# Second cross-attention's context work done once for all batches, ahead of its stage

## The chip, the core and the metric

One core of one Trainium2 chip runs the whole program. The metric is the time of the device for one execution, in microseconds (us). Engines are called by the names of the profile: PE (TensorE matmuls; PEld its weight loads), DVE (VectorE), ACT (ScalarE), POOL (GpSimd), SP (SyncE, which here only issues DMAs).

## The reference, cut to what matters

The program is a decoder of two layers over x [64, 128, 128], with a layer norm behind each of six sublayers. The change concerns the fifth sublayer, the second layer's cross-attention over ctx_1024 [64 batches, 77 tokens, 128]. All is float32 but the mask, int32.

```python
def _L1_xattn_ref(features, masks, textual_features, q_masks, Ws, W, w, b, Wcw, bcw, Wcb, bcb):
    txt_proj = jnp.einsum('btd,de->bte', textual_features, Ws)
    feat_proj = jnp.einsum('bfd,de->bfe', features, W)
    h = jnp.tanh(txt_proj[:, None, :, :] + feat_proj[:, :, None, :] + b[None, None, :, :][..., 0, :])
    rho = jnp.einsum('bftd,d->bft', h, w[:, 0])
    qm = q_masks.astype(jnp.float32)
    rho = rho + (1.0 - qm)[:, None, :] * NEG
    att = jax.nn.softmax(rho, axis=-1)
    txt_h = jnp.einsum('bft,btd->bfd', att, textual_features)
    w_s = jnp.tanh(jnp.einsum('bfd,od->bfo', txt_h, Wcw) + bcw)
    b_s = jnp.tanh(jnp.einsum('bfd,od->bfo', txt_h, Wcb) + bcb)
    return w_s * features + b_s
```

textual_features is ctx_1024, an input of the program: txt_proj + b, the products of the context with Wcw and Wcb, and the mask term (1 - qm) * NEG depend on no earlier sublayer.

## The kernel before

The program is a row of blocks, one for each sublayer; a block begins when all engines have ended the one before. x stays in SBUF as x_all. The five engines run their own instruction streams, written in order by hand, and wait for one another by semaphores. Two blocks matter here.

**butterfly_weights** (L825, names b_...) multiplies the butterfly stages of the first layer's FFN into two dense matrices: nine stages on DVE (`stages(dve, ..., "u")`, two rows) and nine on POOL (`"d"`, one row), four products (L887) and two sums (L891) of a stage on DVE and half of that on POOL. SP loads the stages' weights three ahead (L868). PE and ACT only turn and copy the end result. butterfly_ffn (f_...) follows with its loop over 16 groups of 4 batches, at whose end SP loads the constants of the next block.

**attentions_1** (L1073) runs the second layer's self-attention (s_...) and its cross-attention (t_...) as one software pipeline. The helper `rounds` writes the body 12 times plain, then a loop of 13 passes that holds four rounds, then a tail. Round i has four quarters, c = 0 to 3, and in each every engine takes a step for several batches at once: batch i is loaded, i - 1 gets its queries, i - 1 to i - 3 are in the self-attention, and the cross-attention follows with BEHIND = 4: batch i - 4 is loaded and turned, i - 5 projected, i - 6 gets its sums and tanh, i - 7 its scores, i - 8 its softmax, i - 9 its gates and norm. `back(c, k)` gives the batch and the quarter that lies k quarters back.

A round of the cross-attention for one batch, before the change:
- SP (L1207 to L1209) loads the 128 rows of x, the 77 rows of the context (t_cs) and the mask (t_qm, int32, on all partitions).
- PE turns both, L1348 and L1349, in c = 3 of that round. ACT copies them out in c = 0 of the next (L1423 t_xT, L1424 t_cT).
- PE in c = 1: L1318 (features by W), L1319 (context by Ws), L1321 (context by Wcw and Wcb, each spread over 128 columns in t_wc, two matmuls). A float32 matmul is two records.
- ACT in c = 2 copies t_feat, t_txt (with the bias) and t_cw (L1444, L1445, L1448).
- DVE in c = 2 makes the mask term for the batch, L1560 t_m and L1564 t_mk, two TENSOR_SCALARs on 128x77. It is followed by the norm of another batch (L145) and by the sums of chunk 3 (L1476).
- The sums t_args (feature plus projected token, 16 tokens x 128 features on 128 partitions) come in five chunks a batch: DVE makes chunk 0 in c = 0 and chunk 3 in c = 2 (L1476), POOL chunk 1, 2 and 4 in c = 0, 1 and 2 (L1603), behind its normalisation of probabilities s_pn (L1616). POOL's s_pn waits for DVE's reciprocal s_rden (L1503).
- ACT takes tanh of each chunk (L1384), PE reduces it (L1287), DVE copies the scores out (L1496), adds t_mk (L1577), takes the maximum; the gate averages are two custom DVE instructions (L1552, one operand t_ex, the other t_cw), behind the reciprocal L1550, which stands once in each round, in c = 1.

Each quarter of the self-attention goes PE L1237 (queries by the folded weights) to DVE L1489 (copy out) to PE L1250 (scores) to DVE L1510 (maximum), and on to ACT's exponentials (L1375), DVE L1503, POOL L1616, PE L1260 (turn the probabilities), DVE L1517 or ACT L1412 (copy), PE L1272. PE L1242 computes values in c = 0 and 1 and needs the PSUM bank that DVE L1489 has just read.

## Time and profile before

| what | value |
|---|---|
| median of 3 runs | 3737.54 us (3733.49 to 3742.83) |
| profiled execution, its own time | 3745.17 us |
| its span, first to last instruction | 3743.4 us |
| mean granted TensorE clock | 0.928 of full |
| busy in the span: PE, DVE, ACT, POOL | 3187.5, 2748.2, 2184.4, 2033.0 us |
| butterfly_weights, in the trace | about 1137 to 1226 us |
| attentions_1, in the trace | about 1365 to 3178 us |

The profile has one execution. Busy time counts a waiting instruction as busy where the wait is inside it, after it was issued; idle time in front of an instruction is a wait for a semaphore. Times in the rows are us from the span's start.

### The profile page before, as it was taken

The numbers are of one execution on the slowest core, as the hardware profiler recorded it, in microseconds if no ns is written. First come the engines' busy times: TensorE is split into PE (matmuls) and PEld (weight loads), VectorE is DVE, ScalarE is ACT, GpSimd is POOL, SyncE is SP. The second block draws the span as 40 slices with busy tenths as digits, with TensorE's granted clock in tenths as the row PEclk, the third lists the DMA queues.
The fourth block names the chain that finished last, engine by engine and source line by source line (L and its number), as shares of the span: only waits on it lengthen the run. The fifth ranks groups of instructions, "written<-read, shape, count | busy, mean of one in ns | idle before, by whom it ended". The sixth has DMA issues, their size and how long they took to land. (4 is left out here: it accounts for less than half of the span.)

```text
span 3743.4 us, 76826 instructions
## 1 busy us (share of the span) xinstructions
PE 3187.5 (85%) x22146; PEld 2200.0 (59%) x22146; DVE 2748.2 (73%) x5247; ACT 2184.4 (58%) x6314; POOL 2033.0 (54%) x1984
## 2 busy tenths in 40 slices
PE   6999999999780889999889988898988986489993
PEld 3555555555660567666666666666666662467772
DVE  5888888888678446888887988888877888224544
ACT  4666666666570336777667776676766775133331
POOL 4666666766236115655555655555555555276335
PEclk9999999999895889999999999999999996589996
DMA  1100000003113110000000000000000001133332
GB/s 51 41 5 4 5 5 4 5 4 119 34 38 111 40 34 10 8 11 9 8 11 8 10 9 8 11 8 8 10 8 8 11 8 36 30 101 97 83 88 69
DMA packets 140894, 109.67 MB, mean 29 GB/s; under 512 B 23931, under 2 KB 126779, under 8 KB 140347
## 3 DMA queue, kind: packets, MB, share of 16 engines
q1 hardware_dynamic: 129616, 87.66, 8.1%
q0 software_dynamic: 8192, 16.79, 1.5%
q8 instruction: 174, 2.85, 0.3%
q10 hardware_dynamic: 2795, 1.41, 0.2%
q14 instruction: 117, 0.96, 0.1%
...
## 5 line engine op out<-in xcount | busy, mean ns | idle before, releaser
L1384 ACT ACTIVATE t_th<-t_args 128x2048 f32<-128x2048 f32 (+1 forms) x320 | 594.8, 1861 | 252.8 <-DVE t_args L1476 235.3
L1616 POOL TENSOR_TENSOR s_pn<-s_p,s_rden 128x512 f32<-128x512 f32 x256 | 266.1, 1040 | 749.9 <-DVE s_rden L1503 737.8
L1603 POOL TENSOR_TENSOR t_args<-t_feat,t_txt 128x2048 f32<-128x2048 f32 (+1 forms) x192 | 653.8, 3406 | 15.0 <-ACT t_th L1384 15.0
L1476 DVE TENSOR_TENSOR t_args<-t_feat,t_txt 128x2048 f32<-128x2048 f32 x128 | 464.6, 3629 | 6.8 <-issue 4.9
L478 ACT ACTIVATE a_pe<-a_pS,a_nmx 128x128 f32<-128x128 f32 x1024 | 290.7, 366 | 281.2 <-DVE a_nmx L416 280.8
L1375 ACT ACTIVATE s_p<-s_pS,s_nm 128x128 f32<-128x128 f32 x1024 | 364.8, 382 | 12.5 <-DVE s_nm L1510 12.4
L1287 PE MATMUL t_pR<-t_th,t_wz 128*32 128x512 f32 (+1 forms) x2560 | 340.5, 607 | 29.3 <-ACT t_th L1384 28.4
L566 POOL TENSOR_TENSOR a_kr<-a_kT,a_hmask 64x1024 f32<-64x1024 f32 x128 | 277.6, 2169 | 122.9 <-ACT a_kT L506 117.9
L1237 PEld LDWEIGHTS s_pP_<-s_xT,s_wa 128*128 128x128 f32 x2048 | 253.5, 194 | 134.8 <-issue 131.1
L1237 PE MATMUL s_pP_<-s_xT,s_wa 128*128 128x128 f32 x2048 | 289.1, 285 | 28.5 <-issue 26.8
L301 PE MATMUL a_pS<-a_kr,a_ql 128*128 128x512 f32 x512 | 271.5, 612 | 32.4 <-ACT a_pe L478 26.4
L1250 PE MATMUL s_pS<-s_xT,s_tT 128*128 128x128 f32 x2048 | 275.3, 277 | 8.0 <-issue 8.0
L1250 PEld LDWEIGHTS s_pS<-s_xT,s_tT 128*128 128x128 f32 x2048 | 272.6, 194 | 9.6
L1242 PE MATMUL s_pP_<-s_wv,s_xT 128*128 128x512 f32 x256 | 163.2, 724 | 118.2 <-DVE s_tT L1489 118.2
L305 PE MATMUL a_pU<-a_kr,a_qu 128*128 128x512 f32 x512 | 262.4, 594 | 0.0
L411 DVE COPY_PREDICATED a_pS<-a_beside,a_bs 128x512 f32<-128x512 uint32 x256 | 242.1, 946 | 24.6 <-issue 3.0
L1489 DVE COPY s_tT<-s_pP_ 128x512 f32<-128x512 f32 x256 | 175.2, 684 | 115.8 <-PE s_pP_ L1237 113.8
L1375 ACT ACTIVATION_READ_ACCUMULATOR s_p<-s_pS,s_nm 128x1 f32 x1024 | 226.7, 221 | 0.0
L2002 DVE TENSOR_TENSOR e_h<-e_sg,e_pU 128x344 f32<-128x344 f32 x160 | 81.8, 511 | 166.5 <-PE e_pU L1833 159.9
L1510 DVE TENSOR_REDUCE s_nm<-s_pS 128x4 f32<-128x512 f32 x256 | 171.5, 670 | 41.7 <-PE s_pS L1250 41.7
L406 DVE COPY_PREDICATED a_pS<-a_above,a_pU 128x512 f32<-128x512 uint32 x256 | 177.3, 693 | 33.6 <-PE a_pU L305 31.8
L1883 ACT ACTIVATE e_sg<-e_pG 128x344 f32<-128x344 f32 x160 | 73.1, 457 | 218.9 <-PE e_pG L1829 218.0
...
## 6 DMA issues: line engine op xcount, KB each, us to landing
...
```

The source lines that it names most:

```text
L301: nc.tensor.matmul(pS[c % 2][:], ql[par][:, g, :], kr[par][:, c * 512:(c + 1) * 512], start=True, stop=True)
L305: nc.tensor.matmul(pU[:], qu[par][:, g, :], kr[par][:, c * 512:(c + 1) * 512], start=True, stop=True).then_inc(s_su, 1)
L478: last = nc.scalar.activation(pe_[c][:, j * S:(j + 1) * S], pS[c % 2][:, j * S:(j + 1) * S], ACT.Exp, bias=nmx[c][:, j:j + 1])
L566: nc.gpsimd.tensor_tensor(heads(kr[par][r, g * 1024:(g + 1) * 1024], 8), spread(kT[par][r, :], 8, 1), spread(hmask[r, :], S, 2), ALU.mult) ...
L1237: last = nc.tensor.matmul(pP[:, j * S:(j + 1) * S], wa[:, HQ * c + j, :], xT[q][:], start=True, stop=True)
L1250: last = nc.tensor.matmul(pS[c % 2][:, j * S:(j + 1) * S], tT[c % 2][:, j * S:(j + 1) * S], xT[par][:], start=False, stop=True, skip_group ...
L1287: last = nc.tensor.matmul(pR[32 * j:32 * j + 32, 0:w * S], wz[:, 31 - r:63 - r], th[TH[k]][:, b0:b0 + w, :].rearrange("p t f -> p (t f)"), ...
L1375: last = nc.scalar.activation(p[c][:, j * S:(j + 1) * S], pS[c % 2][:, j * S:(j + 1) * S], ACT.Exp, bias=nm[c % 2][:, j:j + 1], accum_out= ...
L1384: nc.scalar.activation(th[TH[k]][:, 0:nt, :], args[BUFFER[k][0]][:, 0:nt, :], ACT.Tanh).then_inc(c_th, 1)
L1476: nc.vector.tensor_tensor(args[BUFFER[k][0]][:, 0:nt, :], spread(feat[par][:], nt, 1), spread(txt[par][:, t0:t0 + nt], S, 2), ALU.add).the ...
L1603: nc.gpsimd.tensor_tensor(args[BUFFER[k][0]][:, 0:nt, :], spread(feat[par][:], nt, 1), spread(txt[par][:, t0:t0 + nt], S, 2), ALU.add).the ...
L1616: nc.gpsimd.tensor_tensor(heads(pn[cc % 2][:], HQ), heads(p[cc][:], HQ), spread(rden[cc][:], S, 2), ALU.mult).then_inc(s_pn, 1)
```

## The change

The context projection with its bias, the two gate columns and the mask term of all 64 batches are computed in butterfly_weights and kept in two DRAM tensors: t_txt_all [128, 64, 77], and t_row_all [64, 3, 77] with mask term, Wcw column and Wcb column. The 4928 context rows go in ten chunks of up to 512: ACT issues the loads, PE turns them (four transposes), ACT copies them out, PE multiplies by Ws (one 512-column matmul) and by the two columns (a matmul with 2 output rows), ACT copies both and issues the store of the projection. DVE makes the mask term with two instructions on 64x77 ahead of its nine stages and waits for the mask's load first; SP stores the three rows after its weight loads.

In attentions_1 SP loads of batch i - 4 only the rows of x, and one round later for batch i - 5 its txt tile (128 partitions x 77) and its three rows spread on 128 partitions (t_terms, four buffers of each). PE loses L1349, L1319 and L1321, ACT loses L1424, L1445 and L1448, DVE loses L1560 and L1564, and the sums wait for the load in place of ACT's copy. SP waits at its start until POOL has zeroed t_terms, and four constants (t_ws, t_b, t_wcol twice) and DVE's spreading of t_wcol are gone. The diff, cut to its core (in butterfly_weights the stage counter n is also renamed e):

```diff
@@ -822,7 +822,14 @@
...
-def butterfly_weights(nc, sem, ident, A, w1, b1, w2, b2):
+def context_scratch(nc, n):
+
+    txt_all = nc.dram_tensor("t_txt_all", [D, n, T2], F32)
+    row_all = nc.dram_tensor("t_row_all", [n, 3, T2], F32)
+    return txt_all, row_all
+
+
+def butterfly_weights(nc, sem, n, ident, A, w1, b1, w2, b2, context):
 
 
...
+        CHUNK = [(t0, min(512, tokens - t0)) for t0 in range(0, tokens, 512)]
+        wt, wcol, tb = sb("b_ws", [D, D]), sb("b_wcol", [D, 2]), sb("b_tb", [D, 1])
+        cs = [sb(f"b_cs{k}", [128, 4, D]) for k in range(3)]
+        cT, txt = ([sb(f"b_{m}{k}", [D, 512]) for k in range(2)] for m in ("cT", "txt"))
+        cw = sb("b_cw", [2, n, T2])
+        shown, not_shown, hidden = sb("b_shown", [n, T2], I32), sb("b_not_shown", [n, T2]), sb("b_hidden", [n, T2])
+        pC, pG = ([ctx.enter_context(nc.psum_tensor(f"b_{m}{k}", [128, 512], F32)) for k in range(2)] for m in ("pC", "pG"))
+        pW = ctx.enter_context(nc.psum_tensor("b_pW", [128, 512], F32))
...
+            sp.wait_ge(s_hid, 1)
+            sp.dma_start(row_all[:, 0, :], hidden[:]).then_inc(s_kept, 16)
+            sp.wait_ge(s_cw, len(CHUNK))
+            for k in range(2):
+                sp.dma_start(row_all[:, k + 1, :], cw[k:k + 1, :, :]).then_inc(s_kept, 16)
+            sp.wait_ge(s_kept, 48)
...
+            dve.wait_ge(s_shown, 16)
+            nc.vector.tensor_scalar(not_shown[:], shown[:], -1.0, 1.0, ALU.mult, ALU.add).then_inc(s_not, 1)
+            dve.wait_ge(s_not, 1)
+            nc.vector.tensor_scalar(hidden[:], not_shown[:], HIDDEN, None, ALU.mult).then_inc(s_hid, 1)
...
+            for r in range(0, nt, 128):
+                w = min(128, nt - r)
+                last = nc.tensor.transpose(pC[j % 2][:, r:r + w], cs[j % 3][0:w, r // 128, :], ident[0:w, 0:w])
+            last.then_inc(s_cp_, 1)
...
+            nc.tensor.matmul(pG[j % 2][:, 0:nt], wt[:], cT[j % 2][:, 0:nt], start=True, stop=True).then_inc(s_gp, 1)
+            if j >= 1:
+                pe.wait_ge(s_cw, j)
+            nc.tensor.matmul(pW[0:2, 0:nt], wcol[:], cT[j % 2][:, 0:nt], start=True, stop=True).then_inc(s_wp, 1)
...
+            act.dma_start(shown[:], A["mask_BxS2_ik0"]).then_inc(s_shown, 16)
+            for j in range(3):
+                load_context(act, j)
...
+                    t0, nt = CHUNK[j]
+                    act.wait_ge(s_cp_, j + 1)
+                    if j >= 2:
+                        act.wait_ge(s_wp, j - 1)
+                    nc.scalar.copy(cT[j % 2][:, 0:nt], pC[j % 2][:, 0:nt]).then_inc(s_cT, 1)
+                    if 3 <= j + 2 < len(CHUNK):
+                        load_context(act, j + 2)
+                if j >= 1:
+                    t0, nt = CHUNK[j - 1]
+                    act.wait_ge(s_gp, j)
+                    if j >= 3:
+                        act.wait_ge(s_tk[(j - 1) % 2], 16 * ((j - 1) // 2))
+                    nc.scalar.activation(txt[(j - 1) % 2][:, 0:nt], pG[(j - 1) % 2][:, 0:nt], ACT.Identity, bias=tb[:]).then_inc(s_txt, 1)
+                    act.wait_ge(s_wp, j)
+                    nc.scalar.copy(cw[:].rearrange("k b t -> k (b t)")[:, t0:t0 + nt], pW[0:2, 0:nt]).then_inc(s_cw, 1)
+                    act.wait_ge(s_txt, j)
+                    act.dma_start(flat[:, t0:t0 + nt], txt[(j - 1) % 2][:, 0:nt]).then_inc(s_tk[(j - 1) % 2], 16)
...
-        rows, cs, qm = pair("t_xs", [S, D]), pair("t_cs", [T2, D]), pair("t_qm", [S, T2P], I32)
-        rowsT, cT = pair("t_xT", [D, S]), pair("t_cT", [D, 128])
-        feat, txt = pair("t_feat", [D, S]), pair("t_txt", [D, T2P])
-        cw, mk = ([sb(f"t_{m}{k}", [S, *w]) for k in range(4)] for m, w in (("cw", (2, 128)), ("mk", (T2P,))))
+        rows, rowsT, feat = pair("t_xs", [S, D]), pair("t_xT", [D, S]), pair("t_feat", [D, S])
+        txt = [sb(f"t_txt{k}", [D, T2P]) for k in range(4)]
+        terms = [sb(f"t_terms{k}", [S, 3, T2P]) for k in range(4)]
...
+            sp.wait_ge(c_zero, 5)
...
-                    if awaited(t - 1):
-                        sp.wait_ge(c_m1, t - 1)
                     sp.dma_start(rows[par][:], x_all[:, bass.ds(t, 1), :].rearrange("s b d -> s (b d)")).then_inc(c_x[par], 16)
-                    sp.dma_start(cs[par][:], A["ctx_1024"][bass.ds(t, 1), :, :].rearrange("b t d -> (b t) d")).then_inc(c_x[par], 16)
-                    sp.dma_start(qm[par][:, 0:T2], A["mask_BxS2_ik0"][bass.ds(t, 1), :].broadcast_to([S, T2])).then_inc(c_x[par], 16)
-            rounds(sp, n, BEHIND, body, PEEL_1)
+                if on(BEHIND + 1):
+                    t = i - BEHIND - 1
+                    in_registers(sp, 2 * (t - 3), 3 * (t - 3))
+                    if awaited(2 * (t - 3)):
+                        sp.wait_ge(c_acc, 2 * (t - 3))
+                    if awaited(3 * (t - 3)):
+                        sp.wait_ge(c_sump, 3 * (t - 3))
+                    if awaited(2 * (t - 3)):
+                        sp.wait_ge(c_sumd, 2 * (t - 3))
+                    sp.dma_start(txt[(u + 3) % 4][:, 0:T2], txt_all[:, bass.ds(t, 1), :].rearrange("d b t -> d (b t)")).then_inc(c_t[q], 16)
+                    sp.dma_start(terms[(u + 3) % 4][:, :, 0:T2], row_all[bass.ds(t, 1), :, :].broadcast_to([S, 3, T2])).then_inc(c_t[q], 16)
+            rounds(sp, n, BEHIND + 1, body, PEEL_1)
...
-                        pe.wait_ge(c_cT, t + 1)
-                        nc.tensor.matmul(pN[:, 0:128], wf[:], rowsT[q][:], start=True, stop=True)
-                        nc.tensor.matmul(pN[:, 128:256], wt[:], cT[q][:], start=True, stop=True)
-                        for k in range(2):
-                            last = nc.tensor.matmul(pN[:, 128 * (k + 2):128 * (k + 3)], wc[:, k, :], cT[q][:], start=True, stop=True)
-                        last.then_inc(c_fg, 1)
+                        pe.wait_ge(c_xT, t + 1)
+                        nc.tensor.matmul(pN[:, 128:256], wf[:], rowsT[q][:], start=True, stop=True).then_inc(c_fg, 1)
...
-                        pe.wait_ge(c_x[par], landed(t, par) * 3)
+                        pe.wait_ge(c_x[par], landed(t, par))
                         if awaited(t):
-                            pe.wait_ge(c_cw, t)
-                        nc.tensor.transpose(pN[:, 0:S], rows[par][:], ident[:])
-                        nc.tensor.transpose(pN[:, S:S + T2], cs[par][:], ident[0:T2, 0:T2]).then_inc(c_xp, 1)
+                            pe.wait_ge(c_feat, t)
+                        nc.tensor.transpose(pN[:, 0:S], rows[par][:], ident[:]).then_inc(c_xp, 1)
...
-                        nc.scalar.copy(cT[q][:, 0:T2], pN[:, S:S + T2]).then_inc(c_cT, 1)
...
-                        nc.scalar.copy(feat[q][:], pN[:, 0:128]).then_inc(c_feat, 1)
-                        nc.scalar.activation(txt[q][:], pN[:, 128:128 + T2P], ACT.Identity, bias=b[:]).then_inc(c_txt, 1)
-                        if awaited(2 * (t - 3)):
-                            act.wait_ge(c_acc, 2 * (t - 3))
-                        nc.scalar.copy(cw[(u + 3) % 4][:], pN[:, 256:512].rearrange("p (k t) -> p k t", k=2)).then_inc(c_cw, 1)
+                        nc.scalar.copy(feat[q][:], pN[:, 128:256]).then_inc(c_feat, 1)
...
-                dve.wait_ge(c_txt, t + 1)
+                terms_loaded(dve, t, par)
                 buffer_free(dve, t, k)
                 nc.vector.tensor_tensor(args[BUFFER[k][0]][:, 0:nt, :], spread(feat[par][:], nt, 1),
-                                        spread(txt[par][:, t0:t0 + nt], S, 2), ALU.add).then_inc(c_sumd, 1)
+                                        spread(txt[ring][:, t0:t0 + nt], S, 2), ALU.add).then_inc(c_sumd, 1)
...
-                            nc.vector.tensor_tensor_reduce(scr[par][:, k, :], ex[par][:], cw[u][:, k, 0:T2], 1.0, 0.0, ALU.mult,
+                            nc.vector.tensor_tensor_reduce(scr[par][:, k, :], ex[par][:], terms[u][:, k + 1, 0:T2], 1.0, 0.0, ALU.mult,
...
-                    if c == 2 and on(BEHIND + 1):
-
-                        t = i - BEHIND - 1
-                        dve.wait_ge(c_x[q], landed(t, q) * 3)
-                        if awaited(t - 1):
-                            dve.wait_ge(c_mk, t - 1)
-                        nc.vector.tensor_scalar(m1[q][:, 0:T2], qm[q][:, 0:T2], -1.0, 1.0, ALU.mult, ALU.add).then_inc(c_m1, 1)
-                        dve.wait_ge(c_m1, t + 1)
-                        if awaited(t - 3):
-                            dve.wait_ge(c_rho, t - 3)
-                        nc.vector.tensor_scalar(mk[(u + 3) % 4][:, 0:T2], m1[q][:, 0:T2], HIDDEN, None, ALU.mult).then_inc(c_mk, 1)
```

On DVE in the loop, quarter c = 2, before: x_all<-t_z is the norm of batch i - 9, t_args the sums of chunk 3.

```order
L1510 TENSOR_REDUCE s_nm<-s_pS 128x4
L1557 ISA
L1560 TENSOR_SCALAR t_m<-t_qm 128x77
L1564 TENSOR_SCALAR t_mk<-t_m 128x77
L145 TENSOR_SCALAR x_all<-t_z,t_mv,t_rstd 128x128
L1185 REGISTER_ALU
L1476 TENSOR_TENSOR t_args<-t_feat,t_txt 128x2048
```

The same place after the change:

```order
L1594 RECIPROCAL s_rden<-s_den 128x4
L1601 TENSOR_REDUCE s_nm<-s_pS 128x4
L145 TENSOR_SCALAR x_all<-t_z,t_mv,t_rstd 128x128
L1280 REGISTER_ALU
L1567 TENSOR_TENSOR t_args<-t_feat,t_txt 128x2048
```

The norm now stands directly behind the maximum s_nm, where t_m stood, and the sums behind it.

On PE in the loop, quarter c = 1, before: t_pN is the bank of the projections, s_pT_ the turned probabilities.

```order
L1242 MATMUL s_pP_<-s_wv,s_xT 128x512
L1317 REGISTER_ALU
L1318 MATMUL t_pN<-t_xT,t_w 128x128
L1319 MATMUL t_pN<-t_cT,t_ws 128x128
L1321 MATMUL t_pN<-t_cT,t_wc 128x128 x2
L1255 REGISTER_ALU
L1260 MATMUL s_pT_<-ident,s_pn 128x128 x4
L1272 MATMUL s_pY_<-s_pT,s_v 64x128 x4
```

The same place after the change:

```order
L1347 MATMUL s_pP_<-s_wv,s_xT 128x512
L1422 REGISTER_ALU
L1423 MATMUL t_pN<-t_xT,t_w 128x128
L1360 REGISTER_ALU
L1365 MATMUL s_pT_<-ident,s_pn 128x128 x4
L1377 MATMUL s_pY_<-s_pT,s_v 64x128 x4
```

The turn of the probabilities stands one matmul behind the values s_pP_ in place of four.

## Rows read from the trace of the kernel before

**Rows 1.** Stretch by stretch: us, busy us (instructions) of PE, PEld, DVE, ACT, POOL, clock, DMA, GB/s.

```profile
1640.00:1860.00 220.00, 197.63 (x1541) 141.65 (x1543) 180.07 (x281) 155.90 (x417) 123.71 (x88) 0.95 0.04 9
```

**Rows 2.** Groups of instructions, 1640 to 3040 us: line, operation, count | busy us, mean ns.

```profile
L1564 DVE TENSOR_SCALAR t_mk<-t_m 128x77 f32<-128x77 f32 x50 | 144.7, 2893 | 1.7
```

**Rows 3.** Timeline, quarter c = 2 of a round: start us, us, engine, line, operation [idle before].

```profile
2204.90 1.04 POOL L1616 TENSOR_TENSOR s_pn<-s_p,s_rden 128x512 f32<-128x512 f32 x1 [1.31 <-DVE s_rden L1503]
2205.24 0.76 DVE L1560 TENSOR_SCALAR t_m<-t_qm 128x77 f32<-128x77 int32 x1
2205.90 2.97 POOL L1603 TENSOR_TENSOR t_args<-t_feat,t_txt 128x1664 f32<-128x1664 f32 x1
2206.03 2.89 DVE L1564 TENSOR_SCALAR t_mk<-t_m 128x77 f32<-128x77 f32 x1
...
2209.10 2.28 DVE L1476 TENSOR_TENSOR t_args<-t_feat,t_txt 128x2048 f32<-128x2048 f32 x1
```

**Rows 4.** Timeline, quarters c = 0 and 1 behind it: DVE, POOL and PE.

```profile
2217.17 3.61 POOL L1603 TENSOR_TENSOR t_args<-t_feat,t_txt 128x2048 f32<-128x2048 f32 x1
2217.74 5.18 DVE L1476 TENSOR_TENSOR t_args<-t_feat,t_txt 128x2048 f32<-128x2048 f32 x1 [0.38 <-issue]
2223.58 1.13 PE L1242 MATMUL s_pP_<-s_wv,s_xT 128*128 128x512 f32 x2 [1.92 <-DVE s_tT L1489]
2224.76 0.39 PE L1319 MATMUL t_pN<-t_cT,t_ws 128*128 128x128 f32 x2
2225.43 0.60 PE L1260 MATMUL s_pT_<-ident,s_pn 128*128 128x128 f32 x4
2226.13 3.61 POOL L1603 TENSOR_TENSOR t_args<-t_feat,t_txt 128x2048 f32<-128x2048 f32 x1
2226.68 3.15 DVE L145 TENSOR_SCALAR x_all<-s_y,s_mv,s_rstd 128x128 f32 x1
```

**Rows 5.** Timeline of a later tail round: a gate average of DVE beside POOL's sums.

```profile
3134.43 3.71 POOL L1603 TENSOR_TENSOR t_args<-t_feat,t_txt 128x2048 f32<-128x2048 f32 x1 [5.74 <-ACT t_th L1384]
...
3137.22 1.02 DVE L1552 CUSTOM_DVE_ANT_0 t_scr<-t_ex,t_cw 128x77 f32<-128x77 f32 x1
```

**Rows 6.** Timeline: DVE's reciprocal L1550, once a round; starts of six rounds.

```profile
1540.65 0.15 DVE L1550 RECIPROCAL t_rden<-t_den 128x1 f32<-128x1 f32 x1
...
1955.81 0.15 DVE L1550 RECIPROCAL t_rden<-t_den 128x1 f32<-128x1 f32 x1
...
1983.00 0.15 DVE L1550 RECIPROCAL t_rden<-t_den 128x1 f32<-128x1 f32 x1
...
2203.59 0.15 DVE L1550 RECIPROCAL t_rden<-t_den 128x1 f32<-128x1 f32 x1
...
2229.75 0.15 DVE L1550 RECIPROCAL t_rden<-t_den 128x1 f32<-128x1 f32 x1
...
3064.93 0.15 DVE L1550 RECIPROCAL t_rden<-t_den 128x1 f32<-128x1 f32 x1
```

**Rows 7.** Timeline of a long round: DVE waits for PE; PE's values behind its idle time.

```profile
1967.72 0.69 DVE L1489 COPY s_tT<-s_pP_ 128x512 f32<-128x512 f32 x1 [0.80 <-PE s_pP_ L1237]
...
1976.83 1.89 PE L1242 MATMUL s_pP_<-s_wv,s_xT 128*128 128x512 f32 x2 [2.11 <-DVE s_tT L1489]
```

**Rows 8.** Stretch table as in group 1: one microsecond behind that idle time.

```profile
1978.00:1979.00 1.00, 1.00 (x4) 0.49 (x3) 0.04 (x1) 0.45 (x2) 0.92 (x3) 0.50 0.00 0
```

**Rows 9.** Timeline where the loop goes back: DVE's first copy of the new pass.

```profile
2161.07 0.69 DVE L1489 COPY s_tT<-s_pP_ 128x512 f32<-128x512 f32 x1 [3.33 <-PE s_pP_ L1237]
```

**Rows 10.** Timeline: the loads of SP in a round, behind DVE's L145 of c = 1.

```profile
2204.48 0.39 SPq L1208 DMA_DIRECT2D t_cs<-in_ctx  x1
2205.07 0.35 SPq L1209 DMA_DIRECT2D t_qm<-in_mask_BxS_ik  x1
```

**Rows 11.** Stretch table and timeline: butterfly_weights, and DVE's first product there.

```profile
1130.00:1240.00 110.00, 12.37 (x39) 7.41 (x38) 80.15 (x68) 6.63 (x10) 54.94 (x35) 0.52 0.31 104
1145.80 3.82 DVE L887 TENSOR_TENSOR b_tu<-b_u,b_wu 128x512 f32<-128x512 f32 x4 [8.52 <-DMA b_wu<-in_L_ffn_up_weights]
```

More of the change, by code:

```diff
@@ L923, in _, with butterfly_ffn @@
+            for k in range(2):
+                act.wait_ge(s_tk[k], 16 * ((len(CHUNK) + 1 - k) // 2))
             act.wait_ge(s_t, 2)
             nc.scalar.copy(w2[:], p2[:].rearrange("p (c d) -> p c d", c=4)).then_inc(s_b2, 1)
-def butterfly_ffn(nc, sem, n, x_all, ident, A, ahead):
+def butterfly_ffn(nc, sem, n, x_all, ident, A, ahead, context):
     G = 4
@@ L939, in butterfly_ffn @@
         w2, b2 = sb("f_w2", [128, C, D]), sb("f_b2", [128, D])
-        butterfly_weights(nc, sem, ident, A, w1, b1, w2, b2)
+        butterfly_weights(nc, sem, n, ident, A, w1, b1, w2, b2, context)
         xs = [sb(f"f_xs{k}", [S, G, D]) for k in range(2)]
@@ L1064, in attentions_1_weights, with attentions_1 @@
         (wv[:], A["s_wvT"]), (wo[:], A["L1_attn_w_o"].rearrange("(m p) d -> p m d", p=128)), (hide[:], A["hide"]),
-        (wt[:], A["L1_xattn_Ws"]), (wf[:], A["L1_xattn_W"]), (wcol_w[:], A["L1_xattn_w"]),
-        (b[:], A["L1_xattn_b"].rearrange("o d -> d o")),
-        (wcol[:, 0, :], A["L1_xattn_Wcw"].rearrange("o d -> d o")),
-        (wcol[:, 1, :], A["L1_xattn_Wcb"].rearrange("o d -> d o")),
+        (wf[:], A["L1_xattn_W"]), (wcol_w[:], A["L1_xattn_w"]),
         (bc[:, 0:1], A["L1_xattn_bcw"].unsqueeze(0).broadcast_to([S, 1])),
         (bc[:, 1:2], A["L1_xattn_bcb"].unsqueeze(0).broadcast_to([S, 1])))
-def attentions_1(nc, sem, n, x_all, ident, A, weights, ahead):
+def attentions_1(nc, sem, n, x_all, ident, A, weights, ahead, context):
     HQ = 4
@@ L1106, in bank @@
             return ctx.enter_context(nc.psum_tensor(name, [128, 512], F32))
-        wqk, wv, wo, hide, wt, wf, wcol, wcol_w, b, bc = weights
+        wqk, wv, wo, hide, wf, wcol_w, bc = weights
+        txt_all, row_all = context
         wa = sb("s_wa", [D, H, D])
```

125 lines of the change are left out of this document (80 added, 45 removed).

## Prediction

> **What bounds the kernel now.** I read the stretch table first, then the timeline of single rounds of attentions_1, engine beside engine, then the starts of DVE's L1550, which mark the rounds.
>
> In the loop PE is busy for 198 of 220 us, DVE for 180, ACT for 156, POOL for 124, at a mean granted clock of 0.95 [rows 1]. Two engines look like a bound, and the busy time of DVE holds something that is no work: t_mk, a product on 128x77, takes 2.89 us on average [rows 2]. In the timeline it starts at 2206.03 and ends at 2208.92, and POOL's t_args (2205.90 + 2.97) ends at 2208.87 [rows 3]. So t_mk waits for POOL, inside the instruction. DVE's sums do the same in c = 0: 5.18 us beside POOL's 3.61, against 2.28 us without a neighbour [rows 3, 4]; so does the norm L145 (3.15 us, to 2229.83, with POOL's sums ending at 2229.74) [rows 4]. DVE and POOL take turns, and whoever comes second waits for the whole other instruction. Only DVE's 2.28 and the 10.2 us of POOL's three chunks a round are real.
>
> The rounds have kinds. From 1540.65 to 3064.93 there are 55 [rows 6]. By the distance of the L1550 starts, 15 are short, like 2203.59 to 2229.75 (26.16 us); 28 are long, like 1955.81 to 1983.00 (27.19) [rows 6]; 12 close a pass of the loop, and on them falls the rest, (1524.3 - 15 x 26.16 - 28 x 27.19) / 12 = 30.9 us each. In short rounds the circle is DVE and POOL taking turns: DVE is never far behind POOL's last sums. In long rounds DVE also waits for PE, 0.80 us at L1489 [rows 7]: PE came out of 2.11 us of idle time with L1242 at 1.89 us where the short round has 1.13 [rows 4, 7], and a microsecond later the granted clock is 0.50, the lower of its two levels, 1.2 GHz [rows 8]. From there to the next c = 0 PE is late. Where the loop goes back DVE waits 3.33 us for PE [rows 9]. So 40 of 55 rounds are set by PE's stream from L1242 (c = 1) to L1489 (c = 0), 15 by DVE and POOL.
>
> **The mask term leaves DVE.** By busy time t_mk alone is 2.89 us a round, 185 us in 64. That isn't what goes. Behind t_mk stand the norm of t_z and the sums of chunk 3. In the new order the norm stands where t_m stood: it will come while s_pn runs, wait for its end as t_m does (0.76 us, to 2206.00) and get in ahead of POOL's sums. Then DVE's sums come at about 2206.0, POOL's own have begun at 2205.90, and they wait as t_mk did. In c = 0 sums that waited end 2.14 us behind POOL's (2217.74 + 5.18 against 2217.17 + 3.61) [rows 4]. Here that is 2208.87 + 2.14 = 2211.01; today they end at 2209.10 + 2.28 = 2211.38 [rows 3]. **Gain 0.37 us**, on the path of a short round. The stall keeps its length and changes its owner.
>
> The Trainium skill (SBUF — State Buffer, "SBUF: two separate sides") states the same as a rule: DVE instructions with two SBUF inputs and GpSimd instructions share an exclusive lock, and the one that starts first holds it for its whole length. By that rule the 2.89 us pass to the next such instruction; by the busy time they would be gone. Rows 3 and 4 agree with the rule. The sums above stand without it.
>
> **PE loses L1319 and L1321 in c = 1.** They take 2225.43 - 2224.76 = 0.67 us between the features' product and the turn of the probabilities [rows 4]. They lie on PE's stream, so a round set by PE gains **0.67 us**; L1349 (77 columns in c = 3) I leave at nothing. The ends: nothing beyond 0.37 if PE then waits for someone else, and 27.19 - 26.16 + 0.37 = 1.40 in a long round that turns into a short one. I take 0.67, since DVE's own wait there is 0.80 and stays above zero. The half clock lasts as long as before, whatever stands in it, so I don't count these matmuls at half speed.
>
> In a short round the same 0.67 makes DVE's L1517 and the norm L145 earlier: 2226.68 becomes 2226.01, 0.12 us ahead of POOL's 2226.13 [rows 4]. If the norm gets in first, its 3.15 us go, but the gate averages L1552 stand behind it, and one of them took 1.02 us, to 3138.24, beside POOL's sums that ended at 3138.14 [rows 5]. So the wait passes on again. I count nothing; a few tenths are in the range.
>
> **ACT** loses three copies a round. In c = 0 and 2 it waits for DVE's sums anyway, so nothing.
>
> **The loads.** The rows of x stay. Context and mask (issued at 2204.48 and 2205.07 [rows 10]) become txt and terms, one round later, some three times the pieces on SP's queue. The sums that need them start in c = 0 of the next round, 2217.17 [rows 4] against 2205, so there are 12 us for a transfer that takes a few. What is queued behind on SP is s_xs, not needed before c = 0 either. Nothing; if it were late, the sums on both engines would show it. SP's new wait for the zeroing at the start is hidden by PE's folding of the weights.
>
> **Butterfly_weights.** DVE is busy 80 of 110 us, PE 12, ACT 7 [rows 11]. A chunk costs PE two 512-column products of at most 1.89 us each [rows 7] and four turns of about half that in all, 6 us; ten chunks 60 us at most, beside the 80 us that DVE is busy there. So the projection is hidden. Exposed are the start, where DVE waits 8.52 us for the first weights [rows 11] while now the mask, four constants and three context chunks (0.8 MB) share the DMA engines, and two small instructions. Ends: 0 and 5 us (half of that wait again); I take **1.5 us lost**, since the first butterfly weights are issued by another engine at the same time and lie mostly ahead.
>
> **The sum.** Short: 15 x 0.37 = 5.6. Long: 28 x 0.67 = 18.8. Loop ends: 12 x 0.67 = 8.0. The nine other rounds, where the pipeline fills and drains, 3. Less 1.5. That is 34 us. The profiled execution took 3745.2, so 3711; the median was 3737.5, 7.7 us below it, so **3703.5 us**.
>
> **Rivals.**
> 1. *Every round becomes short.* With 0.67 us of slack PE's slow stretch no longer reaches DVE. Then 28 x 1.40 + 15 x 0.37 + 12 x 1.1 + 3 - 1.5 = 59 us: 3678. For it: the long rounds differ by only 1.03 us. Against: DVE waits 0.80 at L1489 alone and elsewhere too.
> 2. *The turns of DVE and POOL flip.* DVE's sums in c = 2 come some 0.1 us behind POOL's, in c = 0 they come 0.57 behind [rows 4]. If they got in first, another 0.5 to 1.3 us a round would go: 3703 - 55 x 0.9 = 3654. Against: a margin of the same sign in each round.
> 3. *The stall really goes:* 3.3 us of every round, t_m with it, 3737 - 200 = 3537. Against it rows 4 and 5, and PE, which holds 40 rounds anyway.
> 4. *Nothing to see:* PE's gain is lost to other waits, or the short rounds turn long. 15 x 0.36 lost leaves 21 us less the 5 of the butterfly; with half of PE's gain lost it is about 3730.
> 5. *Slower: a second slow stretch of PE's clock.* The removed work leaves PE idle for longer ahead of L1242 in c = 0. If the clock drops there too, each drop costs what it costs in c = 1, 1.03 us a round. In all 55 rounds that is 57 us, against 34 gained: 3760. It decides from 33 rounds on. For it: the clock did drop after 2.11 us of idle time and not after 1.92 [rows 4, 7]. Against: in c = 0 the idle time would be under 1 us.
> 6. *The change doesn't do what it says:* the loads land late and the sums wait for them. Against it the 12 us above.
>
> **How the numbers follow.** Forecast, 3690 to 3716, 0.55. Rival 1: 0.15. Rival 2: 0.07. Rival 3: 0.03. Rival 4: 0.12. Rivals 5 and 6: 0.08. Above and below 0.3% (11 us), about what a measurement of this kernel can tell from no change, this gives faster 0.82, same 0.10, slower 0.08; a part of rival 4 still counts as faster. The range that leaves out rivals 3, 5, 6 and the ends of 2 and 4 is 3662 to 3730.
>
> **What would show it.** In c = 2 DVE's sums should take about 5.1 us, not 2.28, and the norm 0.3 to 0.8; if the sums stay near 2.3 there and t_mk is gone, rival 2 or 3 is true. Busy time of DVE should fall by 20 to 30 us, not by 200. PE's L1260 of c = 1 should follow L1242 by one matmul, and DVE's wait at L1489 in long rounds should shrink but stay. L1550 starts: short rounds 25.8, long ones 26.5. A granted clock near 0.5 in c = 0 would speak for rival 5. In butterfly_weights DVE should still be the last to end, within 2 us of today's length. What would make me wrong first is the share of long rounds, since PE's idle time sets it and the rows don't tell what sets the clock.

## The result and the profile after

| | before | after |
|---|---|---|
| median, same session | 3735.51 us (3728.07 to 3742.83) | 3650.04 us (3646.31 to 3650.66) |
| ratio | | 0.9769, 95% interval 0.9748 to 0.979 |
| span of the profiled execution | 3743.4 us | 3648.9 us |

The kernel became 85 us faster, two and a half times the 34 us of the forecast, and below its range. The page of after: span; busy time of the engines (share of the span); one group (busy us, mean ns of one | idle time before).

```profile
span 3648.9 us, 75780 instructions
PE 3130.1 (86%) x21777; PEld 2121.6 (58%) x21777; DVE 2814.2 (77%) x5119; ACT 2163.2 (59%) x6152; POOL 2042.0 (56%) x1982
L1567 DVE TENSOR_TENSOR t_args<-t_feat,t_txt 128x2048 f32<-128x2048 f32 x128 | 647.4, 5058 | 4.3 <-issue 1.1
```

DVE is busy for 66 us longer, in a kernel that is 94 us shorter, though its t_mk ([rows 2], 2893 ns each) is gone. The same sums were L1476 before, with a mean of 3629 ns. Now the timeline of after, quarter c = 1 and then c = 2, where [rows 3, 4] are the rows of before (L1567 was L1476, L1681 was L1603, L1643 was L1552):

```profile
2266.00 0.34 DVE L145 TENSOR_SCALAR x_all<-s_y,s_mv,s_rstd 128x128 f32 x1
2266.13 3.68 POOL L1681 TENSOR_TENSOR t_args<-t_feat,t_txt 128x2048 f32<-128x2048 f32 x1
2266.33 3.57 DVE L1643 CUSTOM_DVE_ANT_0 t_scr<-t_ex,t_terms 128x77 f32<-128x77 f32 x1
...
2271.26 0.78 DVE L145 TENSOR_SCALAR x_all<-t_z,t_mv,t_rstd 128x128 f32 x1
2271.91 2.97 POOL L1681 TENSOR_TENSOR t_args<-t_feat,t_txt 128x1664 f32<-128x1664 f32 x1
2271.96 5.07 DVE L1567 TENSOR_TENSOR t_args<-t_feat,t_txt 128x2048 f32<-128x2048 f32 x1
```

The mask stall didn't go, it changed its owner: the norm takes 0.78 us, and the sums start 0.05 us behind POOL's and take 5.07 us, as foreseen (5.1). In c = 1 the norm of s_y now gets in 0.13 us ahead of POOL, and the gate average behind it waits 3.57 us in its place.

Where the time went is read from POOL's last sums of a batch, 128x1664, which come once a round. (L1550, now L1641, no longer marks rounds evenly, since the instruction ahead of it waits in some rounds and not in others.) The same 55 rounds, first and last start, of before and then of after:

```profile
1517.15 2.97 POOL L1603 TENSOR_TENSOR t_args<-t_feat,t_txt 128x1664 f32<-128x1664 f32 x1
...
3040.27 2.97 POOL L1603 TENSOR_TENSOR t_args<-t_feat,t_txt 128x1664 f32<-128x1664 f32 x1
```

```profile
1516.05 5.01 POOL L1681 TENSOR_TENSOR t_args<-t_feat,t_txt 128x1664 f32<-128x1664 f32 x1
...
2948.79 2.97 POOL L1681 TENSOR_TENSOR t_args<-t_feat,t_txt 128x1664 f32<-128x1664 f32 x1
```

They take 1523.1 us before and 1432.7 after: 90.4 of the 94.5 us. The 12 rounds that close a pass of the loop fell from 367.7 us (30.64 each) to 316.6 (26.38), which is 51 us where the forecast had 8. The other 43 fell from 1155.4 to 1116.2, 39 us where it had 15 x 0.37 + 28 x 0.67 = 24. So most of what was missed is at the loop-back. The timeline of DVE there, last instruction of a pass and first of the next, before and after:

```profile
1714.39 0.23 DVE L1580 TENSOR_REDUCE t_nmx<-t_rho 128x1 f32<-128x77 f32 x1
1718.03 0.69 DVE L1489 COPY s_tT<-s_pP_ 128x512 f32<-128x512 f32 x1 [3.41 <-PE s_pP_ L1237]
```

```profile
1704.98 0.23 DVE L1660 TENSOR_REDUCE t_nmx<-t_rho 128x1 f32<-128x77 f32 x1
1705.60 0.69 DVE L1580 COPY s_tT<-s_pP_ 128x512 f32<-128x512 f32 x1 [0.39 <-PE s_pS L1355]
```

3.41 us of idle time became 0.39. [rows 9] showed the same wait (3.33 us) and put it down to PE. What else differs there is in the table of DMA queues, 1560 to 2990 us (packets, MB, share of 16 engines), of before and then of after:

```profile
q8 instruction: 114, 1.87, 0.5%
q14 instruction: 66, 0.54, 0.1%
```

```profile
q14 instruction: 69, 0.57, 0.1%
q8 instruction: 11, 0.18, 0.1%
```

These queues bring instructions. q8 moved 114 packets of 16 KB in some 13 passes and now moves 11. PE stands still at the loop-back as well, in each of the 12:

```profile
1716.28 1.15 PE L1237 MATMUL s_pP_<-s_xT,s_wa 128*128 128x128 f32 x8 [2.27 <-issue]
```

"Issue" is time in which the engine waits for nothing that the profile shows. So the first theory was: PE's code was loaded anew in each pass, and no longer is, since its loop body lost 56 of some 1690 instructions.

### The profile page after: what moved, and what is told of

The parts are those of the page before. It is cut to its first block and busy times, and to the rows that moved or that the text cites. A ratio compares the mean times of both kernels' runs of the same rounds, so it can differ in the third digit from the quotient of the medians.

```text
span 3648.9 us, 75780 instructions
## 1 busy us (share of the span) xinstructions
PE 3130.1 (86%) x21777; PEld 2121.6 (58%) x21777; DVE 2814.2 (77%) x5119; ACT 2163.2 (59%) x6152; POOL 2042.0 (56%) x1982
## 5 line engine op out<-in xcount | busy, mean ns | idle before, releaser
L1681 POOL TENSOR_TENSOR t_args<-t_feat,t_txt 128x2048 f32<-128x2048 f32 (+1 forms) x192 | 659.9, 3438 | 15.0 <-ACT t_th L1483 15.0
L1567 DVE TENSOR_TENSOR t_args<-t_feat,t_txt 128x2048 f32<-128x2048 f32 x128 | 647.4, 5058 | 4.3 <-issue 1.1
L1392 PE MATMUL t_pR<-t_th,t_wz 128*32 128x512 f32 (+1 forms) x2560 | 350.4, 623 | 30.4 <-ACT t_th L1483 29.0
L1347 PE MATMUL s_pP_<-s_wv,s_xT 128*128 128x512 f32 x256 | 149.4, 667 | 137.8 <-DVE s_tT L1580 137.8
L416 DVE TENSOR_REDUCE a_nmx<-a_pS 128x4 f32<-128x512 f32 x256 | 177.0, 692 | 23.5
```

The costliest lines, as they stand in the source:

```text
L1392: last = nc.tensor.matmul(pR[32 * j:32 * j + 32, 0:w * S], wz[:, 31 - r:63 - r], th[TH[k]][:, b0:b0 + w, :].rearrange("p t f -> p (t f)"), ...
L1567: nc.vector.tensor_tensor(args[BUFFER[k][0]][:, 0:nt, :], spread(feat[par][:], nt, 1), spread(txt[ring][:, t0:t0 + nt], S, 2), ALU.add).th ...
L1681: nc.gpsimd.tensor_tensor(args[BUFFER[k][0]][:, 0:nt, :], spread(feat[par][:], nt, 1), spread(txt[ring][:, t0:t0 + nt], S, 2), ALU.add).th ...
```

## Experiments

Two kinds of edit move code without changing work. A wait on a semaphore that is long satisfied costs an engine an instruction and, as e1, e14 and e15 will show, next to no time; two of them in a row become one instruction (the trace of e2 has 85 more on PE), hence the factor of two. Placed in butterfly_weights, where the engine waits anyway, they move all code behind them (on PE by 85 in this diff); placed in the body, they lengthen it:

```diff
             pe.wait_ge(s_one, 1)
+            for _ in range(2 * 85):
+                pe.wait_ge(s_one, 1)
```

```diff
             def values(a, q, k):
+                if not isinstance(a, int):
+                    for _ in range(2 * 7):
+                        pe.wait_ge(s_wa, 4)
```

The ratio is to the kernel before on the same chip; q8 and q14 are packets from 1560 to 2990 us; the last columns are the mean length of the 12 loop-closing and the 43 other rounds, in us.

| run | median us | ratio (95%) | q8 | q14 | closing | other |
|---|---|---|---|---|---|---|
| before | 3736 to 3746 | 1 | 114 | 66 | 30.64 | 26.87 |
| after | 3650.0 | 0.9769 (0.9748 to 0.979) | 11 | 69 | 26.38 | 25.96 |
| e1: after, PE body longer by 56 | 3648.0 | 0.9745 (0.9728 to 0.9761) | 11 | 69 | 26.38 | 25.98 |
| e2: before, PE moved by 85 | 3730.0 | 0.9962 (0.9948 to 0.9976) | 9 | 67 | 29.92 | 26.77 |
| e3: before, PE moved by 170 | 3725.2 | 0.9944 (0.9927 to 0.996) | 115 | 67 | 30.03 | 26.75 |
| e4: PE's share alone | 3698.1 | 0.9878 (0.9861 to 0.9894) | 9 | 67 | 29.81 | 26.13 |
| e5: before, PE by 85, DVE by 64 | 3709.7 | 0.9934 (0.991 to 0.9958) | 9 | 7 | 27.23 | 27.04 |
| e6: DVE's share alone, PE by 85 | 3692.3 | 0.9883 (0.986 to 0.9906) | 9 | 7 | 27.04 | 26.96 |
| e7: after, DVE's code put back | 3703.0 | 0.9916 (0.9891 to 0.994) | 9 | 127 | 30.03 | 26.21 |
| e8: after, code of both put back | 3706.3 | 0.9922 (0.9898 to 0.9947) | 116 | 127 | 30.16 | 26.24 |
| e9: after, ACT moved by 64 | 3648.8 | 0.976 (0.9747 to 0.9774) | 11 | 69 | 26.39 | 25.92 |
| e10: the same, sums ahead of norm | 3645.9 | 0.9752 (0.9739 to 0.9766) | 11 | 69 | 26.42 | 26.02 |
| e11: PE's share, PE by 85, DVE by 64 | 3674.0 | 0.9824 (0.9807 to 0.984) | 117 | 8 | 27.85 | 26.18 |
| e12: after again, beside e9 and e10 | 3646.5 | 0.9754 (0.974 to 0.9767) | 11 | 69 | 26.40 | 25.92 |
| e13: PE's share, DVE by 64 | 3661.2 | 0.9805 (0.9786 to 0.9824) | 10 | 8 | 26.62 | 26.18 |
| e14: after, DVE moved by 37 | 3649.9 | 0.9773 (0.9755 to 0.9791) | 11 | 68 | 26.39 | 26.01 |
| e15: after, ACT moved by 76 | 3649.9 | 0.9775 (0.9757 to 0.9793) | 11 | 9 | 26.38 | 25.94 |
| e16: after, DVE moved by 60 | 3695.2 | 0.9887 (0.9869 to 0.9904) | 9 | 126 | 30.20 | 26.02 |

### Is it PE's code?

> The kernel after, with 56 waits on an already satisfied semaphore added in PE's loop body (7 ahead of each values matmul, where PE stands idle anyway), so that the body has as many instructions as before, about 1690 against 1636. Theory F (the missing 52 us are PE's code: before, each pass of the loop loaded its code again and PE stood still some 4 us at the loop-back; the shorter body stays resident): the loop-back stall returns, 12 or 13 passes x 4 us, so about 3650 + 50 = 3700 us (3690 to 3710), and queue q8 moves some 110 blocks of 16 KB between 1560 and 2990 us again, not 11. Rival T (the turns of DVE and POOL or the lighter PE stream gave the whole gain): 3650 to 3655, q8 stays at 11.

> The kernel before, with 85 waits on a satisfied semaphore on PE in butterfly_weights, where PE waits for DVE some 80 us anyway: the loop body of attentions_1 is the same, only its place in the code moves by 85 instructions. If residence depends on how the body falls on 256-instruction blocks (114 packets / 13 passes = 8.8 blocks a pass), a body of 1692 instructions covers 7 or 8 blocks by its start, and one of the shifts by 85 and 170 should make it 7: then this run or the next gives 3737 - 50 = 3687 and q8 falls to about 10. If only the length counts: 3737 +- 5 in both, q8 stays at about 114.

> As the run with 85, with 170 waits. Placement theory: one of the two near 3687 with q8 near 10, the other near 3737 with q8 near 114. Length theory: both 3737 +- 5.

In e1 a PE body as long as before is no slower, and q8 stays at 11. So its length isn't it. e2 shows that q8 follows the place, 9 packets where there were 114, with the body unchanged, and PE's L1239 (L1237 before) starts with no idle time; but the time gains only 16 us, 3730 where 3687 was expected. And e3, at 3725 with 115 packets, loads PE's code in every pass and is no slower than e2. The first theory falls: PE's code is loaded again, PE stands still for it, and that isn't the 4 us. The timeline of e2 at the loop-back tells whose they are. PE is early now, and DVE stands still for "issue":

```profile
1715.06 0.23 DVE L1582 TENSOR_REDUCE t_nmx<-t_rho 128x1 f32<-128x77 f32 x1
1718.47 0.69 DVE L1491 COPY s_tT<-s_pP_ 128x512 f32<-128x512 f32 x1 [3.18 <-issue]
```

What e2 and e3 gain is clear of noise, though q8 loads as much in e3 as before. By the 55 rounds e3 gains 12.5 us. A second stop of PE goes with most of it: in 10 of the 12 loop-backs of before PE stands still at L1250 too, 8.0 us in all, and in e3 it never does there:

```profile
1719.46 0.37 PE L1250 MATMUL s_pS<-s_xT,s_tT 128*128 128x128 f32 x1 [0.43 <-issue]
```

The closing rounds of e3 are 7.4 us shorter in all than those of before. The other 5 us lie in the rounds between, and their cause stays open.

### Is it DVE's code?

> The kernel before, its work unchanged, with 85 waits on a satisfied semaphore on PE and 64 on DVE, both in butterfly_weights where the engine waits anyway: the loop bodies of attentions_1 only move in the code of the two engines. With PE moved alone queue q8 fell from 114 to 9 blocks, and the loop-back still took DVE 3.2 us (issue, ahead of L1489's copy) in each pass. Theory P (the 3.2 us are DVE's own code, by its place): the issue time at the loop-back goes, the loop-closing rounds fall from 29.9 to about 27 us, 13 x 3 = 39 us, so 3690 us (3685 to 3700). Rival L (length decides, or the 3.2 us are work that waits for something else): 3730 as with PE moved alone, issue time stays.

The work is that of before, and with DVE's code moved too the loop-closing rounds fall from 29.92 to 27.23 us, the issue time from 3.18 to 0.4, and q14 from 67 packets to 7. So q14's five packets of 8 KB a pass were DVE's, and the stall is DVE waiting for its own code. Nothing else was moved between the two. Against e2 the gain is 21 us in the 55 rounds (1510.2 to 1489.3; by the ratios, 0.9962 and 0.9934, about 10 with 12 either way) and not 39, since the other rounds grew from 26.77 to 27.04: in e2 the round right behind a stall is a short one, 26.44 us on average, in e5 it is 27.14. The stall gave PE time to catch up.

e7 does the reverse, on the kernel after: 23 waits ahead of DVE's loop and 19 in it, five at each c = 0 (four in the last round), put length and place back (the trace counts 305 instructions a pass, before had 304).

> The kernel after, with DVE's code alone put back to the length (19 waits more in the loop body, 304) and to the place (23 waits in butterfly_weights) of before. Theory P: DVE's loop-back costs some 3.2 us again in each of 12 or 13 passes, so 3650 + 39 = 3689 us (3683 to 3697), with issue time ahead of DVE's first copy of a pass. Rival L' (DVE's stall of before came from something else that the change removed): 3650 to 3655, no issue time.

It gave 3703.0, 53 us more, where 39 were expected: the issue time (3.6 to 3.9 us in 12 passes) is there, and q14 moves 127, ten a pass, of which five are not DVE's. Part of the 53 may be the waits in the body: the rounds between the loop-backs are 26.21 us in e7 and 26.02 in e16 below, which has none, 8 us in all. e14 and e16 move DVE's code and leave its length alone:

> The kernel after with 37 waits on a satisfied semaphore on DVE in butterfly_weights and nothing else: DVE's loop body keeps its length and moves by 37 instructions. From the eight runs so far: a body fits if it covers at most three blocks of 8 KB (128 instructions, if an instruction has 64 bytes), and the shift should make this one cover four. Theory P: q14 rises from 69 to about 127 blocks, DVE's issue time of 3.2 to 3.9 us returns, 3646 + 53 = 3700 us (3690 to 3707). Rival L (the 19 instructions of length were what mattered in the changed kernel): 3646 to 3651, q14 69.

> The kernel after with 60 waits on DVE in butterfly_weights and nothing else. The shift by 37 left q14 at 68 and the time at 3650. If a body that covers four blocks of 128 instructions is loaded again, the cases so far (DVE's bodies of before, of the shifted kernels and of the shift by 37) place the start of the loop so that a shift by 60 makes it four: q14 near 127, DVE's issue time of 3.2 to 3.9 us in each pass, 3650 + 53 = 3700 us (3690 to 3707). If it is the length that matters in the changed kernel: 3650, q14 68.

The shift by 37 did nothing, a miss. The one by 60 brought the stall back, at the same length of body:

```profile
1702.90 0.23 DVE L1662 TENSOR_REDUCE t_nmx<-t_rho 128x1 f32<-128x77 f32 x1
1706.38 0.69 DVE L1582 COPY s_tT<-s_pP_ 128x512 f32<-128x512 f32 x1 [3.25 <-issue]
```

```profile
q14 instruction: 126, 1.03, 0.2%
q8 instruction: 9, 0.15, 0.0%
```

In the 3.25 us of that standstill, 1703.13 to 1706.38, the table of queues shows two packets and nothing else:

```profile
q14 instruction: 2, 0.02, 1.6%
```

So 60 harmless waits on DVE, far ahead of the loop, cost 43 to 45 us (ratio 0.9887 against 0.9773 of e14, 3695.2 against 3649.9 us): the place decides. By my count of the program, DVE's body starts at these instructions modulo 128, with these lengths a pass (the traces confirm the lengths and the distances between the starts, not the starts themselves): loaded again at 33 (304 and 305) and 70 (285); not loaded at 9 (284), 10 (285), 47 (285) and 97 (304). That fits one rule, an estimate from these runs: the body stays if it covers at most three blocks of 128 instructions (8 KB each, if an instruction has 64 bytes), and is loaded again if it covers four. The rule has one free number, fitted to all seven cases: the start must lie 48 to 52 instructions further on than my count. e14 was forecast before it was fitted and missed, e16 after and came true. The Trainium skill (Runtime: NRT & Kernel Launch, "Instruction fetch mechanics") says that most engines have a buffer of 32 KiB (PE 128 KiB), refilled in blocks of 16 KiB with 256 instructions, and that a taken branch out of the current window of two such blocks stalls until the target is fetched. The traces agree with the stall, 3.25 us here, but q14 moves packets of 8 KB, and in e5 a PE body of 1692 instructions, some 6.6 blocks of 256, goes round with hardly a load (9 packets in 13 passes).

e9 and e15 ask whose the other five packets of after are.

> The kernel after, its work unchanged, with 64 waits on a satisfied semaphore on ACT in butterfly_weights, so that ACT's loop body lies elsewhere in its code. In the trace of after queue q14 moves 5 blocks of 8 KB a pass, as before, but DVE's loop-back stall is gone, and with DVE's code put back it moved 10 a pass: so the 5 of after should be another engine's, ACT's. Theory P: q14 falls from 69 to about 7 between 1560 and 2990 us; the loop-closing rounds, 26.4 in after against 26.0 for the others, lose up to 0.4 us, 12 x 0.4 = 5 us: 3645 us (3640 to 3652). Rival: the 5 blocks are POOL's or SP's and stay at 69, 3650.

> The kernel after with 76 waits on ACT in butterfly_weights, which puts ACT's loop body to the place modulo 128 that it had before the change, where DVE's five blocks a pass were all that q14 moved. Theory: the five blocks a pass of after are ACT's, q14 falls from 69 to about 7, and the time stays within 5 us of 3646, since ACT is nowhere late. Rival: q14 stays at 69, so they are not ACT's.

e9 missed, q14 stayed at 69; e15 gave 9. They are ACT's, and with them or without them the time is the same, as ACT is nowhere late.

### What the change is worth by itself

> The kernel after, with the code of PE (56 waits more in the body, 181 ahead of it) and of DVE (19 more, 23 ahead) at the length and place of before. Theory P: q8 back to some 110 blocks, loop-closing rounds near 30 us, and what is left is what the forecast counted, the work alone: 3737 - 34 = 3703 us (3690 to 3710). Rival: only DVE's part returns (3689) or none (3650).

e8 does the work of after with the code of PE and DVE where it lay before: 3706.3, ratio 0.9922, so 29 us (20 to 38) gained, where the forecast had 34. The waits in DVE's body may hide up to 8 us more (e7). In its trace the closing rounds lost 5.8 us (361.9 against 367.7) for the 8.0 foreseen, the others 26.9 (1128.5 against 1155.4) for 24.

The 29 us hold only while both codes are loaded again. With nothing of DVE's and PE's loaded again, the work of before takes 3709.7 (e5, 0.9934) and that of after 3650.0 (0.9769), 60 us apart (62 by the ratios). So the 85 us of the change are 29 for the work and 56 for the code if the work is taken away first, and 25 for the code and 60 for the work if the code is moved first. The stalls hide some 20 to 30 us of what the work is worth.

The parts, e4 and e11 and e13 for PE, e6 for DVE:

```diff
-                        nc.tensor.matmul(pN[:, 128:256], wt[:], cT[q][:], start=True, stop=True)
-                        for k in range(2):
-                            last = nc.tensor.matmul(pN[:, 128 * (k + 2):128 * (k + 3)], wc[:, k, :], cT[q][:], start=True, stop=True)
...
-                        nc.tensor.transpose(pN[:, S:S + T2], cs[par][:], ident[0:T2, 0:T2]).then_inc(c_xp, 1)
```

> The kernel before, with only PE's share of the change: L1319, L1321 and L1349 are left out, and ACT's copies read the features' columns in their place (so the context projection is missing from the result); DVE keeps L1560 and L1564, SP and ACT keep all they had. Theory F: 28 x 0.67 + 12 x 0.67 for PE's stream and 12 or 13 x 4 for the loop-back, so 3737 - 27 - 50 = 3660 (3650 to 3675), q8 near 11. Rival T: without DVE's part nothing of the unexplained 52 us, 3737 - 27 = 3710. Rival D (DVE's mask stall was worth more than 6 us after all): as T, 3710, and the rest shows in a run with DVE's part alone.

> The kernel before with PE's share of the change alone (as in the run above that left L1319, L1321 and L1349 out) and both code shifts of the unchanged kernel (85 on PE, 64 on DVE), so that nothing is loaded again. Against 3710 of the shifts alone: the forecast's 0.67 a round in 55 rounds gives 37 us, 3673; if PE's slow stretch no longer reaches DVE and every round turns short (27.2 to 26.1) it is 55 us, 3655. With 3692 for DVE's share alone (18 us), the parts add up to the 60 us of after only in the second case plus or minus 15.

> The kernel before with PE's share of the change alone (L1319, L1321, L1349 left out, so the context projection is missing from the result) and only DVE's code moved by 64; PE's code stays where it was in the first run of PE's share alone, where q8 moved 9 blocks. So nothing is loaded again. Against 3710 of the unchanged work in that state: the forecast's 0.67 a round in 55 rounds would be 37 us, 3673; rival 1 of the forecast (every long round turns short, 27.1 to 26.1) 55 us, 3655. The last run of PE's share had rounds of 26.19 between the loop-backs and 22 us lost at them, 3674 - 22 = 3652, which speaks for rival 1.

> The kernel before with PE moved by 85 as in the first shift, and only DVE's share of the change: L1560 and L1564 are left out (the mask term is zero in the result), and SP's wait for them. DVE's body has 284 instructions in place of 304, and begins elsewhere. Against 3730 of PE moved alone: the forecast's own step for the mask gives 15 x 0.37 = 6 us, at most 0.37 in each of 55 rounds = 20, so 3710 to 3724 if DVE's loop-back stall stays, and 3671 to 3685 if it goes with the shorter body (theory P allows both, the issue time ahead of L1489's copy tells which). Rival B (DVE's busy time counts, 2.9 us a round): 3730 - 150 = 3580.

While DVE's code is loaded again, PE's share is worth 32 us (e4 against e2), near the 27 of the forecast; against before it is 46 us by the ratio, far from the 77 of the first theory. Where nothing is loaded again it is 48 us (e13 against e5; 44 by the 55 rounds of the traces): every round turns short, 26.18 against 27.04, rival 1. Of this the forecast's 0.67 gives 37 us, as PE sets nearly all 55 rounds in e5 (43 of them last over 27 us) and not 40. e11 was meant to show that and didn't, since its moved PE code fell where it is loaded again, q8 117; beside e13 it gives the price of that where DVE doesn't hide it, 15 us in the 12 closing rounds (334.2 against 319.4; 13 by the medians, 7 by the ratios). DVE's share is 17 us by the medians (e6 against e5; the ratios, each known to 0.0024, leave 7 to 31) and 5.4 us by the 55 rounds (1489.3 against 1483.9), for the 6 of the forecast. The rounds are those of the two profiled executions, which are 6.8 us apart themselves (3706.9 and 3700.2), so how much DVE's share is worth isn't settled. e6 also missed the 3671 to 3685 expected of it, since the stall that goes with it is worth 10 to 21 us and not 39. By the rounds both shares make 49 us of the 54 to 58 between e5 and the runs of after (1431.3 to 1435.2); what the rest is wasn't tried alone.

The other 7 to 11 us of PE's share, beyond 0.67 a round, go along with a change in the granted clock. PE's L1242 (here L1246 and L1244) comes out of the same idle time in e5 and in e13:

```profile
2318.68 1.67 PE L1246 MATMUL s_pP_<-s_wv,s_xT 128*128 128x512 f32 x2 [2.11 <-DVE s_tT L1493]
```

```profile
2319.39 1.12 PE L1244 MATMUL s_pP_<-s_wv,s_xT 128*128 128x512 f32 x2 [2.11 <-DVE s_tT L1486]
```

The stretch table of the time behind it, e5 and then e13 (us, PE, PEld, DVE, ACT, POOL, clock, DMA, GB/s):

```profile
2320.00:2322.00 2.00, 2.00 (x10) 1.86 (x9) 0.00 (x0) 1.66 (x9) 1.92 (x4) 0.50 0.00 0
```

```profile
2319.00:2322.00 3.00, 2.61 (x20) 1.64 (x24) 2.39 (x6) 3.00 (x8) 1.82 (x4) 1.00 0.00 0
```

e5 runs at 1.2 GHz for some 3 us of the round, e13 at 2.4 GHz. Of 1260 slices of 1 us in the loop (seven stretches of 180 us, the first from 1600), 118 are below 0.6 of the full clock in e5, 58 in e13, 99 in before, 88 in e8 and 67 in after. So the slow stretch came half as often with the shorter stream; idle time alone doesn't tell when. What sets the clock stays open, and that it is what gives the 7 to 11 us is argued from these counts, not shown by a run of its own.

### Can the turns of DVE and POOL be made better?

e10 puts DVE's sums of c = 2 ahead of the norm:

```diff
+                    if c == 2 and on(BEHIND + 2):
+                        sums(i - BEHIND - 2, par, (u + 2) % 4, 3)
                     if c == 2 and on(BEHIND + 5):
...
-                    if c == 2 and on(BEHIND + 2):
-                        sums(i - BEHIND - 2, par, (u + 2) % 4, 3)
```

> As the run with ACT's code moved, and in c = 2 DVE makes the sums of chunk 3 (L1567) ahead of the norm L145. Theory R (rival 2 of the forecast): the sums come while POOL's s_pn runs, get in ahead of POOL's t_args and take 2.3 to 3 us, not 5.1; POOL's t_args then starts 2.3 us later and the norm waits for it. DVE ends its c = 2 about a microsecond earlier, POOL 2.3 later; POOL's next work is some 2.7 us behind, so a gain of 0.3 to 0.9 us in the rounds that DVE sets: 3610 to 3640. Rival Q (POOL's own chain ends c = 2 later, and ACT's tanh of chunk 4 and PE's reduction with it): 3650 to 3690.

The turns flip as theory R says:

```profile
2266.77 2.85 DVE L1569 TENSOR_TENSOR t_args<-t_feat,t_txt 128x2048 f32<-128x2048 f32 x1
2267.42 5.02 POOL L1683 TENSOR_TENSOR t_args<-t_feat,t_txt 128x1664 f32<-128x1664 f32 x1
2269.53 2.99 DVE L145 TENSOR_SCALAR x_all<-t_z,t_mv,t_rstd 128x128 f32 x1
2272.44 0.68 DVE L1582 COPY s_tT<-s_pP_ 128x512 f32<-128x512 f32 x1
```

The sums take 2.85 us, POOL's 5.02 in place of 2.97, and the norm waits for POOL, 2.99. Between the copies of c = 2 and c = 3 lie 6.94 us (from 2265.50), in after 6.96. Both instructions still run one behind the other; only who waits has changed. 3645.9 against 3646.5 of e12 and 3648.8 of e9 is no gain, and the 3610 to 3640 of theory R are missed.

## Why the forecast was wrong, step by step

- **The mask term**: the mechanism was right. The stall passed to the sums (5.07 us for 5.1), the norm takes 0.78, and the short rounds are 25.66 us for 25.8. That DVE's busy time would fall by 20 to 30 us was wrong, it rose by 66. Among the groups from 1560 to 2990 us the sums grew from 3602 to 5275 ns, which is the two a round taking over t_mk, but the gate averages also grew from 221 to 1138 ns, two a round, while the norm of s_y, whose stall they took, fell only from 2052 to 1501. The rule as the prediction gives it names DVE instructions with two inputs, and so covers the sums; t_mk and the norm are TENSOR_SCALARs and waited for POOL all the same [rows 3, 4].
- **PE's stream**: 0.67 a round was right in the state that I costed it for (e4: 32 us for 27; e8). Where nothing is loaded again the term is 44 to 48 us. PE then sets nearly all 55 rounds and not 40, which makes it 37, and for the rest the step that fell is "the half clock lasts as long as before": it is granted less often (118 to 58 slices from e5 to e13).
- **The loop-closing rounds** are the step that failed. The term 12 x 0.67 = 8 us measured 51, of which e8 leaves 6 to the work and 45 to the code. I read the 3.33 us of [rows 9] as a wait for PE's work. It was DVE's and PE's code being loaded, both late at the same time, so that the profile named PE. The bound that I gave a round, 1.40, was taken from rounds inside a pass and said nothing of a loop end. The change removed this by accident: it moved DVE's body by 23 instructions and shortened it by 19, and it is no longer loaded again (by the estimated rule above either alone would have done). With the code put back (e8), the closing rounds are 30.16 us, where the forecast's own step says 30.64 - 0.67 = 29.97.
- **Loads**: right, nothing; t_terms lands 3.8 us after its issue. **Butterfly_weights**: 1.5 us expected, 2.3 measured. DVE copies the finished weights at 1227.28 and not at 1223.52, but 1.5 of these 3.8 us were there when the block began (its first DVE instruction at 1138.70 and 1137.22). DVE waits for the mask until 1147.49 and then another 1.59 us for its first weights, so that its first product starts 10.8 us into the block, not 8.6 [rows 11]. That the added loads, which share the DMA engines with the weights, delay these is likely and wasn't tried alone.

```profile
1138.70 0.06 DVE L925 MEMSET b_ones<- 1x1 f32 x1 [0.95 <-PEq L2152]
...
1147.49 0.19 DVE L927 TENSOR_SCALAR b_not_shown<-b_shown 64x77 f32<-64x77 int32 x1 [8.73 <-DMA b_shown<-in_mask_BxS_ik]
...
1149.50 2.50 DVE L916 TENSOR_TENSOR b_tu<-b_u,b_wu 128x512 f32<-128x512 f32 x4 [1.59 <-DMA b_wu<-in_L_ffn_up_weights]
...
1227.28 0.43 DVE L932 COPY f_w<-b_u 128x512 f32<-128x512 f32 x1
```

- **Rivals**: the likeliest case held for the work in the state of before (29 us for 34). In the state that after itself is in, with nothing of DVE's and PE's loaded again, the work is worth 60, and there rival 1 (59) held: every round turned short. None of the six named the loop-back. Rival 2's price (3654) came out near the result by luck, from another cause; e10 made its turns flip and they are worth nothing. Rival 3 is refuted by the timeline (the sums take 5.07 us) and rival 5 by the clock (99 half-clock slices before, 67 after).
